# Four gated residual layers on 64 blocks: other PSUM halves, order of W3 chunks and load order for the first two tiles

**Trace summary.** How to read it: one execution, slowest core, us unless ns; L and a number is a source line. 1 busy time by engine, 2 the same in 40 slices (tenths; PEclk the granted TensorE clock), 3 DMA queues, 4 the chain that set the end, 5 groups by cost and what they waited for, 6 DMA issues and landing times.

```text
span 1280.0 us, 22919 instructions
## 1 busy us (share of the span) xinstructions
PE 1214.3 (95%) x6743; PEld 586.1 (46%) x6744; DVE 683.1 (53%) x1672; ACT 542.3 (42%) x621; POOL 41.7 (3%) x71
## 2 busy tenths in 40 slices
PE   2978799999999999999998999999999999999998
PEld 1433344444444544444444444444444444444443
DVE  5856376344647435664764647435547446355462
ACT  4864355125344216534555344126253225262441
POOL 0100000000000000000000000000000000000000
PEclk9989899999999999999999999999999999999999
DMA  7601664437363346636556353346363364463611
GB/s 256 261 1 31 185 184 99 83 67 205 67 189 82 67 88 193 198 70 193 164 122 192 66 183 81 72 107 181 70 197 67 67 185 96 83 198 80 185 32 34
DMA packets 212070, 159.31 MB, mean 124 GB/s; under 512 B 193904, under 2 KB 194032, under 8 KB 202832
## 3 DMA queue, kind: packets, MB, share of 16 engines
q1 hardware_dynamic: 203408, 96.12, 33.7%
q10 hardware_dynamic: 8640, 62.92, 12.8%
HBM read 95.57 MB, written 16.78 MB: 88 GB/s over the span
## 4 chain that ended last, share of the span: by engine, by line
PE 82%; DMA 4%; DVE 4%; ACT 3%; issue 3%; ACTq 3%; SPq 1%; DVEq 1%
PE psY L1387 43%; PE psZ L1556 21%; PE psY L1402 4%; PE psZ L1327 3%; PE psZ L1562 3%; PE psS L1370 3%; DMA x2T<-parts 3%; PE psZ L1570 2%; PE psS L1378 1%; DVE w L870 1%; ACTq L593 1%; ACT w L495 1%; DVE parts L939 1%; ACT parts L532 1%; ACT w L488 1%
## 5 line engine op out<-in xcount | busy, mean ns | idle before, releaser
L1387 PE MATMUL psY<-w,x3T 128*128 128x512 f16 x1536 | 342.1, 380 | 6.8 <-DVE w L870 3.8
L1387 PE MATMUL psY<-w,x1T 128*128 128x512 f16 x1536 | 339.4, 379 | 1.9 <-DVE w L870 1.2
L1556 PE MATMUL psZ<-w,x2T 128*128 128x512 f16 x1248 | 278.6, 379 | 4.6 <-DMA x2T<-parts 4.6
L1387 PEld LDWEIGHTS psY<-w,x3T 128*128 128x128 f16 x1536 | 147.7, 98 | 193.9 <-issue 15.6
L1387 PEld LDWEIGHTS psY<-w,x1T 128*128 128x128 f16 x1536 | 146.7, 98 | 171.4 <-issue 2.1
L1556 PEld LDWEIGHTS psZ<-w,x2T 128*128 128x128 f16 x1248 | 119.5, 98 | 147.3 <-issue 6.7
L939 DVE SCALAR_TENSOR_TENSOR parts<-xs,scale,parts 128x1024 f16<-128x1024 f32 x93 | 119.4, 1284 | 101.7 <-ACT parts L532 101.7
L870 DVE SCALAR_TENSOR_TENSOR w<-raw,wscale,w 128x2048 f32 (+1 forms) x64 | 147.9, 2351 | 42.7 <-ACT w L488 42.7
L488 ACT ACTIVATE w<-raw,wscale 128x2048 f32 (+1 forms) x64 | 124.7, 1995 | 62.1 <-DVE wscale L774 52.4
L532 ACT ACTIVATE parts<-xs,scale 128x1024 f16<-128x1024 f32 x93 | 106.8, 1148 | 60.6 <-DVE scale L906 50.5
L539 ACT ACTIVATE x3T<-xs 128x1024 bf16<-128x1024 f32 x30 | 31.7, 1057 | 225.0 <-DVE xs L968 225.0
(11 more groups left out here) (206 smaller groups left out, 812.2 us busy)
## 6 DMA issues: line engine op xcount, KB each, us to landing
raw<-in_W ACTq DMA_DIRECT2D x60, 1024.0 KB, 8.4
xs<-in_x SPq DMA_DIRECT2D x62, 256.0 KB, 3.5
out<-xs SPq DMA_DIRECT2D x60, 256.0 KB, 2.9
w<-in_W SPq DMA_DIRECT2D x8, 1024.0 KB, 7.7
raw<-in_W SPq DMA_DIRECT2D x4, 1024.0 KB, 11.1
w<-in_W SPq DMA_DIRECT2D x62, 16.0 KB, 2.1
w<-in_A SPq DMA_DIRECT2D x1, 640.0 KB, 4.8
w<-in_A SPq DMA_DIRECT2D x1, 544.0 KB, 5.8
```

What stands on the lines that cost most here:

```text
L1387: nc.tensor.matmul(psY[:, n * BANK:n * BANK + BANK], xt[:, xp, k, :], w[:, wp, k * D + n * BANK:k * D + n * BANK + BANK], start=(k == 0 an ...
L1556: last = nc.tensor.matmul(psZ[:, cols], xT[1][:, xp, k, :], weights2(v, wp, k, n), start=start, stop=stop)
```

**Old kernel.**

| what | before |
|---|---|
| median of 3 runs (lowest to highest) | 1282.51 us (1280.18 to 1283.04) |
| the profiled execution: its own time, its span | 1282.15 us, 1280.0 us |
| TensorE matmul busy | 1214.3 us (95%) |
| VectorE, ScalarE busy | 683.1 us (53%), 542.3 us (42%) |
| mean granted TensorE clock | 0.993 of full speed |
| TensorE busy and granted clock from 0 to 60 us | 34.42 us, 1.00 |
| from 60 to 100 us | 32.45 of 40 us, 0.91 |
| from 100 to 125 us | 19.52 of 25 us, 1.00 |
| from 125 to 165 us | 31.98 of 40 us, 0.87 |
| from 165 to 210 us | 43.47 of 45 us, 1.00 |

**Computes.**

```python
x = x + einsum('bct,bcd->bdt', x, W0[adapter])                      # layer 0: 64x64 per block
x = x + x @ W1.T + 0.5 * (x @ A1[label]) @ B1.T                     # layer 1: shared W1, low rank 32
x = x + x @ W2[adapter].T                                           # layer 2: one of 16 1024x1024 matrices
logits = x @ Wr.T + 5 * one_hot(language)                           # layer 3: top 2 of 8 experts
gates = softmax(top2(logits))
x = x + x @ W3.T + 2 * sum_e gates[e] * (x @ A3[e]) @ B3[e].T
```

**Modification.** For tiles 0 and 1 the sums of layers 1 and 2 stand in psY for tile 0's layer 1, psZ for tile 1's layer 1, psZ for tile 0's layer 2 and psY for tile 1's layer 2, and the waits of the products change with that. The transposition of tile 1's low-rank part stands one half product earlier on TensorE, and the copy of it ahead of three chunks of the adapter on ScalarE. The split of A3 and B3 goes ahead, W3's bounds and splits are reordered, tile 0's layer 3 takes each chunk of W3 through both column ranges with the gates behind all chunks, and the loads of tile 3 are issued after the first transposing DMA (tile 2's x1) and no longer after tile 0's store.

```diff
@@ -304,6 +304,11 @@
 
             return isinstance(u, int) and (u == 0 or n < 2 and u == 1 or n > 0 and is_last(u))
 
+        def sums_of(layer, u):
+            if isinstance(u, int) and u < 2 and layer < 3:
+                return psZ if u == 1 else psY
+            return psZ if layer == 2 else psY
+
         def unscale_of(n, u):
             column = 3 + n if is_second(u) else 3 if n == 2 and is_last(u) else n
             return unscale[:, column:column + 1]
@@ -424,9 +429,9 @@
             load_w3()
             tile_loads(2)
             transpose_parts(0, 2)
+            tile_loads(3)
             transpose_parts(2, 1)
             store(0)
-            tile_loads(3)
             transpose_parts(1, 2)
             transpose_parts(0, 3)
             store(1)
@@ -653,27 +658,28 @@
             row_bound(1, 0)
             high_part(1, 0)
             high_first_adapter([0])
+            high_small(AT_A3, a3raw, a3, K * N3, A3_)
+            high_b(b3raw, b3[:, HI, :], P, (b3_loaded, 16), B3_)
             copy_high_transposed(1, 0)
+            copy_lowT(1)
             high_first_adapter([1, 2, 3])
             act.drain().then_inc(tile_whi, 2)
-            copy_lowT(1)
             act.wait_ge(wscale_ready, AT_A3)
             act.wait_ge(partmax_ready, AT_W3 * UNITS)
-            bound_w3([0, 1])
+            bound_w3([0])
             row_bound(1, 1)
+            bound_w3([1])
+            high_part(1, 1)
             bound_w3([2])
-            high_part(1, 1)
+            copy_high_transposed(1, 1)
             bound_w3([3])
-            copy_high_transposed(1, 1)
             row_bound(2, 0)
-            high_small(AT_A3, a3raw, a3, K * N3, A3_)
-            high_b(b3raw, b3[:, HI, :], P, (b3_loaded, 16), B3_)
             high_part(2, 0)
-
-            act.wait_ge(fixed_lo, 2)
+            high_w3([0])
+            copy_high_transposed(2, 0)
+
+            act.wait_ge(fixed_lo, SMALL_CHUNKS)
             act.wait_ge(b3_ready, 1)
-            high_w3([0])
-            copy_transposed(2, 0)
             high_w3([1, 2, 3])
 
             def next_adapter(t):
@@ -715,8 +721,8 @@
 
             n, prior, slot, _ = next_adapter(1)
             row_bound(0, 2)
+            high_part(0, 2)
             gate_exp(0)
-            high_part(0, 2)
             act.wait_ge(fixed_lo, SMALL_CHUNKS + NCHUNK)
             with act.If(n > 0):
                 act.drain()
@@ -952,7 +958,7 @@
             def add_x2(u):
                 dve.wait_ge(l1_done, u + 1)
                 dve.wait_ge(unscale_ready[0], u + 1)
-                nc.vector.scalar_tensor_tensor(out=rows_of(1, u), in0=psY[:, :], scalar=unscale_of(0, u), in1=rows_of(0, u),
+                nc.vector.scalar_tensor_tensor(out=rows_of(1, u), in0=sums_of(1, u)[:, :], scalar=unscale_of(0, u), in1=rows_of(0, u),
                                                op0=ALU.mult, op1=ALU.add).then_inc(x_ready[1], 1)
 
             def make_x3(u, first):
@@ -965,7 +971,7 @@
                 if not (first or is_last(u) or is_second(u)):
 
                     dve.wait_ge(stored, u * 32)
-                nc.vector.scalar_tensor_tensor(out=x3_of(u), in0=psZ[:, :], scalar=unscale_of(1, u), in1=rows_of(1, u),
+                nc.vector.scalar_tensor_tensor(out=x3_of(u), in0=sums_of(2, u)[:, :], scalar=unscale_of(1, u), in1=rows_of(1, u),
                                                op0=ALU.mult, op1=ALU.add).then_inc(x_ready[2], 1)
 
             def make_out(u):
@@ -1248,6 +1254,7 @@
             split_adapter(AT_E, 0, 0, [0])
             row_unscale(1, 0)
             copy_low_transposed(1, 0)
+            fixed_low(AT_A3, a3raw, K * N3, a3, A3_, fixed_hi, 1, fixed_lo)
             split_adapter(AT_E, 0, 0, [1, 2])
             add_x2(1)
             split_adapter(AT_E, 0, 0, [3])
@@ -1255,29 +1262,29 @@
             row_scale(1, 1)
             split_low(1, 1)
             row_unscale(1, 1)
+            add_x3(0, True)
             copy_low_transposed(1, 1)
-            add_x3(0, True)
-            weight_scale_by_tensor(AT_W3, W3_, FROM_W1, least[1])
+            prepare_b3()
+            weight_max(AT_W3, FROM_W1)
             row_scale(2, 0)
-            fixed_low(AT_A3, a3raw, K * N3, a3, A3_, fixed_hi, 1, fixed_lo)
-            prepare_b3()
+            row_max(AT_W3)
+            scale_with_low_rank(AT_W3, psU[:, CAST_AT:CAST_AT + 1], W3_, least[1])
             split_low(2, 0)
             dve.wait_ge(wprep_chain, AT_W3 * WLINKS + WLINKS)
             row_unscale(2, 0)
             low_w3([0])
+            copy_low_transposed(2, 0)
             add_x3(1, True)
             low_w3([1])
+            add_x1(2)
+            low_w3([2])
+            row_scale(0, 2)
+            low_w3([3])
+            split_low(0, 2)
             link(nc.vector.tensor_scalar(c3[:, :], wscale[:, W3_:W3_ + 1], winv[:, A3_:A3_ + 1], 2.0,
                                          ALU.mult, ALU.mult))
             link(nc.vector.tensor_scalar(c3[:, :], c3[:, :], winv[:, B3_:B3_ + 1], None, ALU.mult))
-            low_w3([2])
-            choose_experts(0)
-            add_x1(2)
-            low_w3([3])
-            row_scale(0, 2)
-            weigh_experts(0)
-            split_low(0, 2)
-            gate_rows(0)
+            make_gates(0)
             n, prior, slot = new_adapter(dve, 2, 0)
             make_out(0)
             next_scale(1, n, prior, slot)
@@ -1380,11 +1387,11 @@
                                                 start=(k == 0 and xp == HI), stop=(k == K - 1 and xp == LO))
                 last.then_inc(la1_done, 1)
 
-            def product(xt, w, n, blocks):
+            def product(xt, w, n, blocks, sums=psY):
 
                 for k in blocks:
                     for i, (xp, wp) in enumerate(PASSES):
-                        nc.tensor.matmul(psY[:, n * BANK:n * BANK + BANK], xt[:, xp, k, :],
+                        nc.tensor.matmul(sums[:, n * BANK:n * BANK + BANK], xt[:, xp, k, :],
                                          w[:, wp, k * D + n * BANK:k * D + n * BANK + BANK],
                                          start=(k == 0 and i == 0), stop=False)
 
@@ -1396,10 +1403,10 @@
             FIRST, SECOND = range(K // 2), range(K // 2, K)
             LOW_FIRST, LOW_SECOND = range(6), range(6, K)
 
-            def low_rank(n, terms, done, half_done=None):
+            def low_rank(n, terms, done, half_done=None, sums=psY):
 
                 for i, (lhsT, b) in enumerate(terms):
-                    last = nc.tensor.matmul(psY[:, n * BANK:n * BANK + BANK], lhsT, b[:, n * BANK:n * BANK + BANK],
+                    last = nc.tensor.matmul(sums[:, n * BANK:n * BANK + BANK], lhsT, b[:, n * BANK:n * BANK + BANK],
                                             start=False, stop=(i == len(terms) - 1))
                 if n == HALVES - 1:
                     last.then_inc(done, 1)
@@ -1413,7 +1420,7 @@
 
             def low_rank1(t, n):
                 pe.wait_ge(lowT_copied, t + 1)
-                low_rank(n, [(lowT[:, :], b1)], l1_done)
+                low_rank(n, [(lowT[:, :], b1)], l1_done, sums=sums_of(1, t))
 
             def layer1_first():
                 pe.wait_ge(xT_ready[0], 16)
@@ -1437,17 +1444,18 @@
                 pe.wait_ge(xT_ready[0], 32)
                 label_projection(1)
                 cast_over(AT_A3, 2)
-
-                pe.wait_ge(x_ready[1], 1)
-                product(xT_of(0, 1), w1, 0, FIRST)
+                xt, sums = xT_of(0, 1), sums_of(1, 1)
+
+                pe.wait_ge(x_ready[0], 2)
+                product(xt, w1, 0, FIRST, sums)
                 row_over(AT_E)
-                product(xT_of(0, 1), w1, 0, range(4, 6))
+                product(xt, w1, 0, range(4, 6), sums)
                 cast_over(AT_E)
-                product(xT_of(0, 1), w1, 0, range(6, K))
-                product(xT_of(0, 1), w1, 1, FIRST)
+                product(xt, w1, 0, range(6, K), sums)
+                product(xt, w1, 1, FIRST, sums)
                 transposes(1, 0)
-                product(xT_of(0, 1), w1, 1, SECOND)
                 low_transpose(1)
+                product(xt, w1, 1, SECOND, sums)
                 for n in range(HALVES):
                     low_rank1(1, n)
 
@@ -1496,18 +1504,23 @@
                 projection3(v)
                 layer0(v + 2)
 
-                pe.wait_ge(x_ready[1], v + 2)
-                for c in range(NCHUNK):
-                    if first:
-
+                if first:
+
+                    pe.wait_ge(x_ready[2], 1)
+                    for c in range(NCHUNK):
                         pe.wait_ge(fixed_hi, SMALL_CHUNKS + c + 1)
                         pe.wait_ge(fixed_lo, SMALL_CHUNKS + c + 1)
-                    product(xT[2], w3, 0, blocks_of(c))
-                product(xT[2], w3, 1, range(0, 2))
-                gated_transposes(v)
-                product(xT[2], w3, 1, range(2, K))
-                if first:
+                        for n in range(HALVES):
```

(19 more changed lines are left out.)

**Outcome.** Change in run time: -1.5%.

| what | after |
|---|---|
| median of 4 runs (lowest to highest) | 1262.55 us (1262.24 to 1264.85) |
| the kernel before beside it, median of 4 runs | 1282.78 us |
| ratio to before, 95% interval | 0.9847 [0.9835, 0.9859] |
| the profiled execution: its own time, its span | 1262.51 us, 1260.3 us |
| TensorE matmul busy | 1210.2 us (96%) |

A forecast was written before the change was run, and what follows sets the result against it. TensorE, busy 95% of the span, was taken as the bound. Tile 3's load gives 10.0 us, the other terms 10.5 less 0.5 for a late DMA: 1282.5 - 20 = 1262.5 us, with 1257 to 1271 holding 8 times in 10.

The forecast's parts named there:

- the turns in PSUM: Tile 1's layer 2 freed from tile 0's x3, about 1 of 2.13 us; some 0.8 us each at two other starts.
- tile 3's load issued early: Layer 0 of tile 3: the 7.43 us wait and slow matmuls behind it go, 7.4 + 1.8 + 0.8 = 10.0 us.
- the transposing DMA that then comes last: Tile 2's layer 2: a transposing DMA becomes the last to arrive, costing 0.5 us.
- the low-rank copy ahead of three chunks: Copy no longer behind three adapter chunks: 4.57 us wait goes, and layer 2's slow start of 48 matmuls, 2.3 us more.
- W3 by chunks through both ranges: W3 product: doubled work per chunk ends a 3.14 us wait, gates stand bare 2 to 3 us; nets about 1 us.
- The third start: One of two other starts, not named, that the PSUM turns were to gain some 0.8 us each.
- the steady order: After the first 160 us: unchanged and nearly gapless, so the front's gain reaches the end almost whole.

**Why the prediction was right.**

The kernel took 1262.55 us where 1262.5 was predicted. The main cause was as forecast: in the first 160 us TensorE waited for other engines and queues, and these waits went. The largest piece is the place of one load in a queue, 10.18 us of the 19.5 us of lead (8.0 net of what it gives back), the next the place of one copy on ScalarE, 5.9 us. That the time was hit to 0.1 us is luck: single terms were off by up to 2 us, in both directions, and one mechanism, the turns in PSUM, was wrong.

| step | forecast | measured in its stretch |
|---|---|---|
| tile 3's load issued early | 10.0 | 10.18 |
| the transposing DMA that then comes last | -0.5 | -2.15 |
| the low-rank copy ahead of three chunks, wait and clock | 4.57 + 2.3 | 4.72 + 1.16 |
| the turns in PSUM, three starts | 1 + 0.8 + 0.8 | 0.87 + 0 + 0.99, which come without the turns too |
| W3 by chunks through both ranges, gates bare | 1 | 3.06 |
| lead that was there ahead of the change, and at the end | 0 | 0.68 + 0.2 |
| together | 20 | 19.7 |

**The load of tile 3, forecast 10.0 us: right, but the wait had a second cause.** Before, TensorE stood idle for 7.43 us ahead of tile 3's layer 0 and then ran two groups of matmuls at a lower clock (3.75 and 7.45 us against 1.93 and 6.64). The forecast laid the wait to the load's place behind tile 0's store. With this load moved alone in the kernel before, the stretch shrank by 10.19 us and the kernel took 1273.04 us against 1284.24; with it alone put back in the kernel after, an idle time of 7.68 us came back and the kernel took 1271.07 us. But the load stood behind tile 1's transposing DMA as well (issued at 124.81 us, the store at 128.28), and what came last was not the rows of x but a block of W0 of 16 KB: issued at 134.9 us, just behind the next adapter's 4 MB, it took 6.9 us to land, against 2.9 at most when it was issued early. An estimate from these rows: landed in 2.9 us, it would have left a wait of 3.3 us (134.9 + 2.9 - 134.5), so some 4 of the 7.43 us came from the crowded transfer and not from the queue's order. No run takes the two apart.

**What it gives back, forecast 0.5 us: right in kind, too small.** Tile 2's layer 2 used to find its transposed rows ready, because TensorE had lost time ahead of it. Now the transposing DMA is last to arrive, with a wait of 1.99 us in the profiled execution (1.44, 1.21, 1.11 and 1.48 in others where the load came early). Where the load was put back there was no wait, and with the turns put back none for the DMA, as TensorE had lost 2.4 us to a lower clock just ahead.

**The copy of the low-rank part, forecast 4.57 us of wait and 2.3 us of slow matmuls: right, the second term oversized.** ScalarE made three high chunks of the adapter (5.79 us) ahead of a copy of 0.26 us that TensorE stood waiting for. The stretch gained 4.72 us of wait and then 1.16 us, not 2.3: at full pace the 48 matmuls catch up with the splits of the adapter and wait 0.38 us for a chunk, and 0.64 us more for the parts of tile 1's x2. With this copy alone put back, the next layer started 5.6 us later and the kernel took 1268.60 us.

**The turns in PSUM, forecast about 1 us at tile 1's layer 2 and some 0.8 us at two other starts: the mechanism was wrong.** The forecast was that sums in another PSUM tile let TensorE start before the old sums are read. At tile 1's layer 1 the turns do remove 0.83 us, and the maximum of the adapter's weights, which is needed a few matmuls later, takes 0.9 us of it back: it is made by ScalarE and VectorE, and no PSUM tile hastens it. At tile 1's layer 2 the 0.87 us gained do not need the turns: with the turns alone put back, that layer waited for the same copy for the same 1.26 us, since VectorE now makes tile 0's x3 ahead of that copy. The kernel took 1264.97 us against 1263.70 beside it, within their intervals. Whether the turns would have gained the same without VectorE's new order is open; the rows of the kernel before suggest it, where ScalarE's copy of the transposed part was done at 85.47 us, and x3, for which alone the old PSUM tile was held, at 86.35.

**The third start, 0.99 us.** Before, the transposes of tile 0's x3 waited 0.85 us for VectorE, which split A3 and B3 first (1.35 and 1.28 us, from 91.84 on). The forecast did not name its third start; this one has the size. With these two moved ahead, the wait is not there, nor is it with the PSUM turns put back, so it was not the turns'. That it was the two splits is read from the traces, and no run isolates it.

**W3 by chunks through both ranges, forecast about 1 us net: too small.** It brought 3.06 us. The forecast set the end of a 3.14 us wait for a chunk of W3 against bare gates of 2 to 3 us; they cost 3.2 (1.27, 0.55 and 1.38). It left out four more waits of the kernel before that go with the old order:

```profile
106.11 1.46 PE L1387 MATMUL psY<-w,x3T 128*128 128x512 f16 x6 [0.65 <-DVE w L870]
...
114.39 0.28 PE L1483 MATMUL psU<-identh,hgp 128*128 128x128 f16 x2 [0.94 <-DVE hgp L1058]
...
121.24 4.06 PE L1387 MATMUL psY<-w,x1T 128*128 128x512 f16 x18 [0.70 <-DVE xs L974]
125.88 0.26 PE L1411 MATMUL psU<-identh,lowp 128*96 128x128 f16 x1 [0.59 <-DVE lowp L998]
```

The last two belong to tile 2's layer 1, which follows: VectorE finishes tile 0 and the low-rank part while TensorE now stands at the gates. All five are 6.02 us, less 3.20 us at the gates 2.8. With the old order alone put back, the stretch was 2.9 us longer and the kernel took 1266.34 us.

Of the lead, 0.68 us was there ahead of the first instruction that the change touches, so it is the spread between executions. That the steady order would carry the lead to the end whole was right: 19.51 us at tile 2's layer 2 and 19.7 us at the end.

**What to carry to other kernels.**

Look first for a small thing that stands behind a large one in program order: a load behind a store that waits for a result, a copy of 0.26 us behind 5.8 us of splits. Such a wait cost TensorE itself and here the clock behind it too, and moving it needed no new buffer. Then look at what is in flight beside a late load: a block of 16 KB issued together with 4 MB took over twice as long to land. When a wait is taken away, ask what the same engine waits for a few instructions on; if that is made by another engine on a schedule of its own, the gain stops there, as with the turns in PSUM, and where it cannot be seen from one trace, an undo of that part alone shows it.

**What the runs showed of the hardware.**

**The low clock comes at different places in executions of the same program.** Behind the idle time of 4.6 us before tile 1's low-rank matmuls, the 48 matmuls took 12.91 us in one execution and 12.21 in another where the program up to there was the same, against 10.5 for 48 at full speed. Behind 7.4 and 7.7 us of idle time, the next 30 took 7.45 us once and 6.64 once. And a wait of 1.27 us, with two short ones ahead of it, was followed by 15 matmuls in 3.41 us in three executions (twice the kernel after, once with the load put back), in 5.10 and 5.09 us in two others. Behind the two or three waits of the bare gates (1.27, 0.55 and up to 1.38 us) the clock stayed whole in three executions and fell in two, where the stretch to the 30 matmuls of tile 2's layer 1 took 8.7 and 10.0 us against 7.6. So idle time of 4.6 us and more was followed by a lower clock in each of the five places between 60 and 160 us that had it, but short waits close together were sometimes too, and the price was between one and three us. The granted clock in these stretches is 1.00 or 0.50 of full speed (0.50 from 80 to 82.5 us with the turns put back, 1.00 in the kernel after). The Trainium skill, "TensorE: Matmul & The Clock Gate", section "What's actually happening", says that the monitor runs free of the kernel's start and that the slow part therefore varies from run to run, between two clock levels; the traces agree, with the 12.91 and 12.21 us and the 0.50 and 1.00 above.

**The profile's clock of the first 34 us is not right in every trace.** The table of the kernel before gives 1.00 for 0 to 60 us. Yet the 16 transposes at 31.21 us, behind 5.35 us of idle time, took 1.87 us against 1.06 later on. In the execution with the load moved alone the same 16 took 1.87 us too, and there the profile lists 0.50 from 26 to 36 us. Both kernels do the same work there, and no reading above rests on that value.

**Small transfers beside a large one land late.** Two blocks of 16 KB took 6.7 and 6.9 us from issue to landing when they were issued with the next adapter's four loads of 1 MB, 7.1 and 7.2 us in the kernel with the load put back, and 1.9 to 2.9 us in the executions where they were issued some 12 us ahead of them. The transposing DMA of tile 2's x2, issued while the last of those loads was still under way, took 9.2 to 9.8 us in all eight executions, those of its x1 and of tile 1's x3 4.3 to 4.8 us.

**A wait bared a second cost.** Behind the six matmuls of tile 0's gated part TensorE stood idle for 1.38 us ("issue") in the kernel after, and not at all with the old order of W3, where the label projection starts at 113.27 us right behind the low-rank matmuls of 111.98 us. In the program a read of the tile's variant and a branch stand between the two. That they were hidden while TensorE's queue still held work, and lie bare once the sequencer itself had to wait for the gates, is argued from these rows, and no run isolates it. One number more speaks for it: from the start of the six matmuls to the start of the label projection it is 2.82 to 2.84 us in all five executions with the new order of W3, whether the six took 1.45 us at full clock or 2.31 at the lower one, so the time does not hang on the matmuls. The Trainium skill, "Perfetto Trace Analysis", section "Sequencer Loop", says that a sequencer pushes engine instructions into a queue and starts control instructions itself, which fits.
